# Second attention of a two-layer transformer: context turned from PSUM before it is divided, v laid out by place, normalising on ScalarE, new tile order

**Profile.** How to read it: one execution, slowest core, us unless ns; L and a number is a source line. 1 busy time by engine, 2 the same in 40 slices (tenths; PEclk the granted TensorE clock), 3 DMA queues, 4 the chain that set the end, 5 groups by cost and what they waited for, 6 DMA issues and landing times.

```text
span 608.2 us, 9288 instructions
## 1 busy us (share of the span) xinstructions
PE 560.7 (92%) x3700; PEld 432.5 (71%) x3700; DVE 328.5 (54%) x482; ACT 233.1 (38%) x372; POOL 337.3 (55%) x309
## 2 busy tenths in 40 slices
PE   7877999999999999999999998888888769999996
PEld 5643454688888888888888877676766558888884
DVE  1898636652544534210025595789994755444066
ACT  0765766322222222210000137978888623333000
POOL 7693001008895675765697662545561549877611
PEclk8997999999999999999999999899997969999998
DMA  9321000005445341121132110000000003322212
GB/s 280 110 71 52 2 2 2 0 2 169 160 138 190 103 139 53 47 57 44 43 105 70 51 70 20 18 19 19 20 20 20 1 16 89 105 70 70 53 52 86
DMA packets 22924, 40.10 MB, mean 66 GB/s; under 512 B 2144, under 2 KB 4576, under 8 KB 22880
## 3 DMA queue, kind: packets, MB, share of 16 engines
q1 hardware_dynamic: 18368, 30.44, 16.6%
q10 hardware_dynamic: 4512, 9.04, 4.5%
HBM read 37.38 MB, written 2.10 MB: 65 GB/s over the span
## 4 chain that ended last, share of the span: by engine, by line
PE 80%; issue 8%; DVE 5%; ACT 3%; POOL 2%; DMA 1%; SPq 0%; POOLq 0%; DVEq 0%
PE banks L454 24%; PE banks L456 23%; PE banks L458 17%; PE banks L547 3%; DVE smax L1070 3%; PE banks L688 3%; PE banks L532 2%; PE banks L591 2%; PE banks L470 2%; PE banks L705 1%; PE banks L582 1%; PE banks L506 1%; DMA b_qkv<-bqkv 1%; POOL rstd L338 1%; ACT vbd L978 1%
## 5 line engine op out<-in xcount | busy, mean ns | idle before, releaser
L454 PE MATMUL banks<-xh,ring 128*128 128x512 f32 x400 | 160.2, 401 | 4.7 <-issue 3.0
L456 PE MATMUL banks<-xl,ring 128*128 128x512 f32 x400 | 159.1, 398 | 0.7 <-issue 0.7
L443 POOL TENSOR_TENSOR ring<-raw,ring 128x512 fp32r<-128x512 f32 x75 | 100.1, 1334 | 5.9
L454 PEld LDWEIGHTS banks<-xh,ring 128*128 128x128 f32 x400 | 77.2, 193 | 22.0 <-issue 4.1
L456 PEld LDWEIGHTS banks<-xl,ring 128*128 128x128 f32 x400 | 77.0, 193 | 17.7 <-issue 1.7
L458 PE MATMUL banks<-xh,ring 128*128 128x512 f32 x224 | 87.2, 389 | 0.0
L338 POOL TENSOR_TENSOR rstd<-mv,half 128x1 f32<-128x1 f32 x32 | 19.5, 609 | 113.1 <-DVE mv L1149 113.1
L439 POOL TENSOR_TENSOR ring<-raw,uscale 128x512 fp32r<-128x512 f32 x42 | 44.5, 1060 | 58.2 <-PE banks L458 56.4
L458 PE MATMUL banks<-ring,hid 128*128 128x512 f32 x184 | 72.8, 396 | 0.0
L454 PE MATMUL banks<-ring,hid 128*128 128x512 f32 x184 | 72.7, 395 | 0.0
L893 ACT CAST hid<-hf 128x512 fp32r<-128x512 f32 x46 | 28.6, 621 | 111.1 <-DVE hf L1173 71.0
(11 more groups left out here) (135 smaller groups left out, 969.2 us busy)
## 6 DMA issues: line engine op xcount, KB each, us to landing
raw<-units SPq DMA_DIRECT2D x87, 256.0 KB, 2.6
scan<-units ACTq DMA_DIRECT2D x8, 1024.0 KB, 6.1
x_tok<-x SPq DMA_DIRECT2D x1, 2048.0 KB, 11.6
out<-x_tok SPq DMA_DIRECT2D x8, 256.0 KB, 2.0
xT<-xT SPq DMA_DIRECT2D x4, 256.0 KB, 4.5
xT<-xT SPq DMA_DIRECT2D x1, 1024.0 KB, 8.2
bias<-b SPq DMA_DIRECT2D x1, 768.0 KB, 4.9
w_qkv<-wqkv ACTq DMA_DIRECT2D x1, 384.0 KB, 3.3
```

What stands on the lines that cost most here:

```text
L443: nc.gpsimd.tensor_tensor(lo, w, hi.bitcast(F32), ALU.subtract).then_inc(w_ready, 1)
L454: nc.tensor.matmul(psum, sh, mh, start=first, stop=False)
L456: mm = nc.tensor.matmul(psum, sh, ml, start=False, stop=last and sl is None)
```

**Timings so far.**

- median of 3 runs: 610.04 us (609.88 to 611.78)
- profiled execution: 609.96 us
- its span: 608.2 us, granted TensorE clock 0.972 of full
- busy: PE: 560.7 us (92%)
- busy: DVE: 328.5 us (54%)
- busy: ACT: 233.1 us (38%)
- busy: POOL: 337.3 us (55%)

**Reference program.**

```python
# second layer; H = 32 heads, D = 16 places each
q = (x @ wq.T + bq).reshape(B, S, H, D)      # k and v likewise
scores = einsum('bshd,bstd->bsht', q, k) / sqrt(D)      # 32 x 32 per token
probs = softmax(scores, axis=-1)
context = einsum('bsht,bstd->bshd', probs, v).reshape(B, S, E)
x = layernorm(x + context)
inter = silu(x @ gate.T * gate_scale) * (x @ up.T * up_scale)
x = layernorm(x + inter @ down.T * down_scale)
```

**Change tried.** The division by the softmax's sum moves behind the transpose: VectorE turns the undivided context and its sums straight from PSUM (`cT`), takes the reciprocal of the turned sums, and GpSimd multiplies and adds the residual. The normalising of the layer norm moves from GpSimd to ScalarE, as scale and shift; VectorE writes the negated mean, and GpSimd multiplies it by the inverse deviation. The columns of v's weights are written by place, then head, so that `vs`, `vT` and v's bias are contiguous; `vT` has one buffer, `qT` two; `kbd` is laid out by block. TensorE's, VectorE's and ScalarE's orders within a step, and behind the loop, are new. Some small tiles also move in SBUF. The diff, cut to its core:

```diff
             # GpSimd
+            def shift_context(s):
                 n = 2 * TILES + s
-                pool.wait_ge(dve_ctx, s + 1)
-                pool.wait_ge(*normalised(n - 2))
-                nc.gpsimd.tensor_tensor(z[:, n % 2, :], ctx1[:].rearrange("p h e -> p (h e)"), x_tok[:, s, :], ALU.add)\
-                    .then_inc(pool_z, 1)
-            def normalise_context(s):
-                n = 2 * TILES + s
+                i = slice(n % 2, n % 2 + 1)
                 inverse_deviation(n)
                 pool.wait_ge(pool_rstd, n + 1)
-                nc.gpsimd.tensor_scalar(x_tok[:, s, :], z[:, n % 2, :], mv[:, n % 2, 0:1], rstd[:, n % 2:n % 2 + 1],
-                                        ALU.subtract, ALU.mult).then_inc(pool_xn, 1)
+                nc.gpsimd.tensor_tensor(nmr[:, i], neg_mean[:, i], rstd[:, i], ALU.mult).then_inc(pool_nmr, 1)
+            def add_context(s):
+                n = 2 * TILES + s
+                pool.wait_ge(dve_rec, s + 1)
+                c = cT[:, 0:E1, :]
+                step(nc.gpsimd.tensor_tensor(c, c, rec1[:].unsqueeze(1).to_broadcast([P, E1, H1]), ALU.mult))
+                pool.wait_ge(*normalised(n - 2))
+                nc.gpsimd.tensor_tensor(z[:, n % 2, :].rearrange("p (h e) -> p h e", e=E1), c.rearrange("p e h -> p h e"),
+                                        x_tok[:, s, :].rearrange("p (h e) -> p h e", e=E1), ALU.add)\
+                    .then_inc(pool_z, 1)
+            def add_value_bias(s):
+                pool.wait_ge(act_ve, s + 1)
+                nc.gpsimd.tensor_tensor(vs[:], vs[:], bias_v[:], ALU.add).then_inc(pool_ve, 1)
...
-                if U_GU1 <= u < U_GU1 + TILES:
-                    s = u - U_GU1
-                    if s >= 3:
-                        normalise_context(s - 3)
-                    pool.wait_ge(act_ve, s + 1)
-                    v = vs[:].rearrange("p e h -> p h e")
-                    nc.gpsimd.tensor_tensor(v, v, bias1[:, 2, :].rearrange("p (h e) -> p h e", e=E1),
-                                            ALU.add).then_inc(pool_ve, 1)
+                if U_GU1 + 3 <= u <= U_GU1 + TILES:
+                    shift_context(u - U_GU1 - 3)
+                if U_GU1 < u <= U_GU1 + TILES:
+                    add_value_bias(u - U_GU1 - 1)
                 if u == U_GU1 + TILES:
-                    for s in range(TILES - 3, TILES):
-                        normalise_context(s)
-                        if s + 1 < TILES:
-                            add_context(s + 1)
+                    add_context(6)
+                    shift_context(6)
+                    add_context(7)
+                    shift_context(7)
             # TensorE
             for s in range(TILES):
-                project1(s)
+                project1(s, 0)
+                if s >= 2:
+                    context1(s - 2)
+                if s >= 1:
+                    scores1(s - 1)
+                if s >= 3:
+                    transpose_x(2, s - 3, 3)
+                project1(s, 1)
+                project1(s, 2)
                 if s == 0:
                     transpose_x(1, 6, 6)
                     transpose_x(1, 7, 7)
-                if s >= 1:
-                    scores1(s - 1)
-                if s >= 2:
-                    context1(s - 2)
-                if s >= 3:
-                    transpose_x(2, s - 3, 3)
             def feed_forward1(w_lo):
                 gate_up(1, 0, w_lo)
-                gate_up(1, 1, w_lo, lambda: scores1(7))
                 context1(6)
+                scores1(7)
+                gate_up(1, 1, w_lo)
+                transpose_x(2, 5, 4)
+                context1(7)
+                transpose_x(2, 6, 5)
                 gate_up(1, 2, w_lo)
-                context1(7)
-                transpose_x(2, 5, 4)
-                gate_up(1, 3, w_lo)
-                transpose_x(2, 6, 5)
-                transpose_x(2, 7, 6)
+                gate_up(1, 3, w_lo, lambda: transpose_x(2, 7, 6))
             # ScalarE
+            def normalise(s):
+                n = 2 * TILES + s
+                act.wait_ge(pool_nmr, s + 1)
+                nc.scalar.activation(x_tok[:, s, :], z[:, n % 2, :], ACT.Identity, bias=nmr[:, n % 2:n % 2 + 1],
+                                     scale=rstd[:, n % 2:n % 2 + 1]).then_inc(act_xn, 1)
             for s in range(TILES):
-                evacuate_v(s)
+                if s >= 1:
+                    k_blocks(s - 1)
+                if s >= 3:
+                    normalise(s - 3)
+                if s >= 1:
+                    v_blocks(s - 1, (0, 1, 2))
                 if s >= 3:
                     x_hi(2 * TILES + s - 3, 3)
-                if s == 7:
-                    k_blocks(s)
                 if s >= 1:
                     exp1(s - 1)
-                if s < 7:
-                    k_blocks(s)
-                if s >= 1:
-                    v_blocks(s - 1)
+                    v_blocks(s - 1, (3,))
+                evacuate_v(s)
+            k_blocks(7)
+            normalise(5)
+            v_blocks(7, (0, 1, 2, 3))
+            exp1(7)
+            normalise(6)
+            x_hi(2 * TILES + 5, 4)
             silu(1, 0)
-            exp1(7)
-            v_blocks(7)
+            x_hi(2 * TILES + 6, 5)
             hidden_hi(1, 0)
             silu(1, 1)
...
             # VectorE
                 step(nc.vector.bn_aggr(mv[:, n % 2, :], stats[:, n % 2, :]))
+                if 2 * TILES <= n < 3 * TILES:
+                    ts(neg_mean[:, n % 2:n % 2 + 1], mv[:, n % 2, 0:1], -1.0, None, ALU.mult)
...
-            def context_divide(t):
+            def turn_context(t):
                 dve.wait_ge(pe_C1, t + 1)
                 if t:
-                    dve.wait_ge(dve_cn, t)
-                c = banks[3][:, :, 0:16 * (E1 + 1)].rearrange("p b (i e) -> p b i e", e=E1 + 1)
-                rec = rec1[:].rearrange("p (b i) -> p b i", b=2)
-                step(nc.vector.reciprocal(rec, c[:, :, :, E1]))
-                for i in range(2):
-                    ins = tt(cn[:, :, 16 * i:16 * i + 16].rearrange("p e i -> p i e"), c[:, i, :, 0:E1],
-                             rec1[:, 16 * i:16 * i + 16].unsqueeze(2).to_broadcast([P, 16, E1]), ALU.mult)
-                ins.then_inc(dve_cn, 1)
-            def turn_context(t):
-                dve.wait_ge(dve_cn, t + 1)
-                if t:
                     dve.wait_ge(pool_z, t)
-                nc.vector.transpose(ctx1[:].rearrange("p h e -> p e h"), cn[:]).then_inc(dve_ctx, 1)
+                c = banks[3][:, :, 0:16 * (E1 + 1)].rearrange("p b (i e) -> p e b i", e=E1 + 1)
+                nc.vector.transpose(cT[:].rearrange("p e (b i) -> p e b i", b=2), c).then_inc(dve_cT, 1)
+                dve.wait_ge(dve_cT, t + 1)
+                nc.vector.reciprocal(rec1[:], cT[:, E1, :]).then_inc(dve_rec, 1)
             for s in range(TILES):
-                evacuate1(s, 0)
                 if s >= 3:
                     moments(2 * TILES + s - 3)
                 if s >= 1:
                     turn_v(s - 1)
-                evacuate1(s, 1)
+                evacuate1(s, 0)
...
-                if s == 7:
-                    turn_qk(s)
+                if s >= 2:
+                    turn_context(s - 2)
+                turn_q(s)
                 if s >= 1:
                     softmax1(s - 1)
-                if s < 7:
-                    turn_qk(s)
                 if s >= 3:
                     x_lo(2 * TILES + s - 3, 3)
+                evacuate1(s, 1)
+                turn_k(s)
                 if s >= 1:
                     turn_probs(s - 1)
-                if s >= 2:
-                    context_divide(s - 2)
-                    if s < 7:
-                        turn_context(s - 2)
+            moments(2 * TILES + 5)
             turn_v(7)
+            turn_context(6)
             softmax1(7)
...
```

More of the change, by code:

```diff
@@ L43 @@
 OT_ON_VECTOR = (2, 3, 4, 5)
+TAIL = 1232
 EPS = 1e-5
@@ L86, in build @@
         bank = [banks[i // 2][:, i % 2, :] for i in range(8)]
+        margin = sb("margin", [P, 1920 // 4])
         x_tok = sb("x_tok", [P, TILES, D])
@@ L93, in build @@
         raw = sb("raw", [P, RAW, 512])
+        z = sb("z", [P, 2, D])
+        sg = sb("sg", [P, 2, N])
+        hf = sb("hf", [P, 2, N])
+        zeros = sb("zeros", [P, 512], BF16)
         ident = sb("ident", [P, P])
@@ L97, in build @@
         fscale = sb("fscale", [P, 3])
-        z = sb("z", [P, 2, D])
-        sg = sb("sg", [P, 2, N])
-        hf = sb("hf", [P, 2, N])
         stats = sb("stats", [P, 2, 6])
@@ L104, in build @@
         half = sb("half", [P, 1])
+        nmr = sb("nmr", [P, 2])
+        neg_mean = sb("neg_mean", [P, 2])
         ones = sb("ones", [P, KC])
@@ L107, in build @@
         low_any = sb("low_any", [1, 1], I32)
-        zeros = sb("zeros", [P, 512], BF16)
+        tail = sb("tail", [P, TAIL // 4])
         s0 = ExitStack()
@@ L155, in build @@
             kpad = sb("kpad", [P, H1, 32], F32, s2)
```

(150 more changed lines are left out.)

10 lines of the change are left out of this document (4 added, 6 removed).

**Effect.** Run time went down by 1.5%.

The changed kernel takes 601.44 us (median of 4, 600.52 to 602.05) beside 609.96 us for the kernel before on the same chip; the ratio is 0.9854, 95% interval 0.983 to 0.9879. It is faster by 1.5%, inside the range and about twice as far from the old time as forecast. Its profiled execution took 602.05 us, with a span of 600.3 us, 7.9 us shorter.

What follows compares the result with a forecast made beforehand. The prediction took VectorE, busy 13.94 of 15.00 us, to set the loop's beat. About 3 us more in the loop and 7 us less behind it gave -4 us: 606 us, range 597 to 615 us.

Steps and rivals of the forecast that it cites:

- The loop: Eight-tile loop of the second attention: VectorE sets the beat; with the new wait the loop comes out about 3 us longer.
- The 1.8 us: VectorE's work per tile in the loop: divided halves gone, turns of v and context cheaper, negated mean added; about 1.8 us less.
- The wait: In the loop from the fourth tile on: VectorE waits for v's bias behind GpSimd's shift, about 2.5 us, over some five tiles.
- The passage: Stretch behind the second attention's loop, where TensorE stood idle 9.1 of 26 us: gets shorter, together 7 us.
- 5 us of chain: Behind the loop: ScalarE normalises the last three tiles, two table loads spared, more products behind the last scores; 5 us less.
- 2 us of clock: Behind the loop, where TensorE's granted clock was 0.80: 2 us less from the clock.
- The way to the other side: Bias wait and late first scores cost more than the passage returns, ending at 615 us; slower by over 0.3% had chance 0.28.
- the late first scores: First tiles of the loop: their scores now stand behind k's whole chain; part of some 3 us more per tile over three.

**Why the prediction missed half of the gain: the direction and two sums held, one term was missing and one cause was wrong.**

The measured outcome, 8.5 us faster, has two main causes. The larger is the new order behind the loop: with only that order put back, the changed kernel took 607.83 us instead of 601.44. The second is where the change puts its tiles in SBUF: the kernel before with those places alone took 605.41 us, 0.9908 of its time, without one changed instruction. Against both stands the loop, 2.7 us longer in the trace. What else the change does showed no gain as it stands: everything but the new order took 607.83 us, the places alone 605.41, on the same chip.

**The step that failed: the sum had no term for the tiles' places.** The forecast was 3 us more in the loop and 7 us less behind it, -4 in all. That tiles move in SBUF was known from the diff, and the sum passed over it. Behind that move, the feed-forward's last products (`down`), whose streamed weights lie in the tile `ring`, start 0.226 instead of 0.233 us apart. The first layer's down stage took 77.76 us instead of 79.92, the second's 39.67 instead of 40.83, with the places alone and in the changed kernel alike. These 3.3 us are most of the gap between the forecast's -4 and the span's -7.9. In measured time the places were worth 5.2 us; what makes up the rest is open. A pad behind the permanent tiles alone, which moves the hidden tiles and not the ring, kept the old pace; so the place of the permanent tiles counts, and which of them and why was not settled.

**The loop: VectorE was to lose 1.8 us of work per tile, but from the fourth tile on to wait about 2.5 us for v's bias, and the loop to come out about 3 us longer.** The 1.8 us held: both halves of the division (0.63 us each) are gone, v's turn fell from 1.07 to 0.71 us, the context's from 1.08 to 0.74, and the negated mean cost 0.15. The wait came, 2.15 us per tile, and the loop came out 2.7 us longer, but the first did not cause the second. With the bias put ahead of the shift, the wait vanished, and a tile still took 14.42 us instead of 14.45 (13.76 in the kernel before). What lengthened the loop is ScalarE. The prediction priced v's new layout on VectorE alone and did not ask who reads the tile next: ScalarE's 16 copies per tile rose from 0.302 to 0.426 us, 2.0 us in all, on an engine that had been busy 12.25 of 15 us. With the normalising added (0.82 us each), and although its copy of v out of PSUM fell from 1.15 to 0.59 us, it became the limit. With v turned into the old layout the copies fell back to 0.302 us, a tile took 13.76 us, and the kernel took 594.39 us, 7 us less. The right size was luck: one overlooked cost stood in for one that was hidden behind it. (With the places alone the loop was 1.6 us longer in its one trace, so a part of the 2.7 us may have another source. The reading of ScalarE does not hang on it, since it compares kernels with the same places.)

The Trainium skill, page "SBUF — State Buffer", section "Door 1: The DMA port swizzle", says that SBUF is read in lines of 16 bytes and that an access which goes to a new line each time pays for it. The copies agree in direction: with neighbouring fp32 elements 0.302 us, with steps of 128 bytes 0.426 us for 128 elements per partition. No run here tries a step inside a line.

**The passage: it was to give back 5 us of chain and 2 us of clock.** The sum held: 4.1 us of chain, and 2.9 us of clock (4.1 us behind the fifth product, less the 1.2 us of the last down stage). In the traces with the old order the clock's part ranges from 1.4 to 2.9 us. The cause was the one named, in the main. The last scores now have three gate and up products behind them instead of two and a half, the last context two instead of one, and the last tile is turned inside the fourth. ScalarE loads its function tables once between 450 and 500 us instead of three times (1.28 us each). So TensorE's wait for the last tile's normalising fell from 4.54 to 1.70 us, and in the first 6 us from the fifth product on the granted clock rose from 0.50 to 1.00, that is, from 1.2 to 2.4 GHz. With the old order a wait of 4.33 us, the three loads and a clock of 0.51 came back. That idle time is paid twice, once as a wait and once as a slower clock behind it. The Trainium skill, page "TensorE: Matmul & The Clock Gate", section "What's actually happening", states that the lower clock is the default and activity releases it; the traces agree, with the 0.50 right behind TensorE's idle stretch. The size of the chain's part had some luck too: ScalarE's dear copies of v stand in the passage as well, and with v in the old layout it took 34.82 us, 8.6 us less than before.

**The way to the other side** was to be that the bias wait and the late first scores cost 3 us more per tile. The wait left the beat as it was as long as ScalarE was slower. The late scores did show: counted from the last residual ahead of the stage, tile 1's started after 34.5 us instead of 31.6. By tile 2 (47.5 and 47.6 us) that was made up; the loop's 2.7 us arose behind it.

**What to carry to other kernels.**

Price a layout at its writer and at every reader: the engine that gains may not be the one that sets the beat, and a wait beside a busier engine costs nothing until that engine is relieved. With ScalarE's copies made cheap (v back in its old layout), moving v's bias ahead of the shift on GpSimd took 0.7 us off each tile; with the dear copies the same move had left a tile's time as it was. Treat moved or added tiles in a diff as a possible change to every product that streams from them, and look at the starts of matmuls in stages that the diff doesn't touch.

**What was not expected of the hardware.**

- Moving the permanent tiles in SBUF, the streamed weights among them, changed TensorE's pace: 0.233 us against 0.226 us from start to start of the 128x512 `down` products with the same instructions, 3%. The feed-forward's gate and up products, which stream the features from tiles that moved too, lasted 0.389 us in the kernel before and in the changed one.
- VectorE's 32x32 transposes straight from PSUM, read in steps of 17 elements and written in order, took 0.737 us for 544 elements per partition, hardly above the 0.706 us for 512 from SBUF; written strided, v's 512 took 1.07 to 1.15 us.
- ScalarE's pass with a scale and a shift per partition took 0.82 us from SBUF for 512 elements, where the prediction had put 0.65; its plain copy from PSUM took 0.59 us.
